# Expert blocks: rows by a transposing load, the output bias as a matmul, one addition later

**Trace summary.** How to read it: one execution, slowest core, us unless ns; L and a number is a source line. 1 busy time by engine, 2 the same in 40 slices (tenths; PEclk the granted TensorE clock), 3 DMA queues, 4 the chain that set the end, 5 groups by cost and what they waited for, 6 DMA issues and landing times.

```text
span 603.4 us, 17873 instructions
## 1 busy us (share of the span) xinstructions
PE 507.4 (84%) x4818; PEld 394.2 (65%) x4819; DVE 497.5 (82%) x1507; ACT 396.0 (66%) x938; POOL 345.3 (57%) x370
## 2 busy tenths in 40 slices
PE   1788887888888888656779999999999999889883
PEld 1555655655655655424668888888888888566652
DVE  2389888888788887778358999999999999679997
ACT  2677676667666765448366666767676766668771
POOL 5222888787878887567116666666666677700000
PEclk9999899899999998768899999999999999989998
DMA  8465665555555653533322333323323222089922
GB/s 266 145 202 171 189 182 178 178 186 181 174 174 183 188 195 127 154 123 111 102 59 83 89 89 88 85 83 86 88 84 88 88 74 74 18 272 273 282 82 71
DMA packets 86229, 83.88 MB, mean 139 GB/s; under 512 B 8412, under 2 KB 66418, under 8 KB 86194
## 3 DMA queue, kind: packets, MB, share of 16 engines
q1 hardware_dynamic: 77266, 65.78, 35.9%
q0 software_dynamic: 8928, 17.67, 8.8%
HBM read 52.73 MB, written 27.41 MB: 133 GB/s over the span
## 4 chain that ended last, share of the span: by engine, by line
PE 42%; DVE 18%; issue 13%; POOL 12%; ACT 8%; DMA 3%; ACTq 1%; SPq 1%; DVEq 1%; POOLq 0%
PE ps L1270 8%; POOL expert_rows L441 7%; PE ps L1106 5%; PE ps L1254 5%; PE ps L1256 4%; PE ps L1255 4%; PE ps L1273 4%; DVE x_all L984 3%; DVE h_lo L871 2%; PE ps L1243 2%; POOL rs L424 2%; PE ps L1074 2%; ACT h_hi L545 2%; DVE work L658 1%; DVE work L648 1%
## 5 line engine op out<-in xcount | busy, mean ns | idle before, releaser
L462 POOL DMA_INDIRECT expert_out<-y_sb,dest x142 | 148.6, 1046 | 91.1 <-issue 60.8
L441 POOL DMA_INDIRECT expert_rows<-xr,idx x128 | 136.0, 1063 | 52.3 <-issue 36.8
L609 ACT ACTIVATE adj_sb<-ps,b 128x256 f32<-128x256 f32 x284 | 111.2, 474 | 66.6 <-PE ps L1256 62.5
L1270 PE MATMUL ps<-w,h_hi 128*128 x568 | 97.4, 273 | 2.3 <-DVE h_lo L1006 1.6
L1006 DVE TENSOR_TENSOR h_lo<-adj_sb,h_hi 128x1024 f16<-128x1024 f32 x71 | 87.6, 1234 | 2.5
L1254 PE MATMUL ps<-xb,w 128*128 128x256 f16 x284 | 77.8, 274 | 3.8 <-ACT adj_sb L609 0.7
L1273 PE MATMUL ps<-w,h_lo 128*128 x568 | 78.2, 219 | 0.0
L1256 PE MATMUL ps<-xb,w 128*128 128x256 f16 x284 | 77.5, 273 | 0.0
L1255 PE MATMUL ps<-xb,w 128*128 128x256 f16 x284 | 77.5, 273 | 0.0
L1133 PE MATMUL ps<-work 128*128 128x128 f32 x512 | 63.0, 283 | 1.7 <-issue 1.4
L1106 PE MATMUL ps<-w_gnn,work 128*128 128x384 f32 x128 | 63.0, 577 | 0.6 <-DVE work L690 0.6
(11 more groups left out here) (165 smaller groups left out, 1204.4 us busy)
## 6 DMA issues: line engine op xcount, KB each, us to landing
adj_sb<-in_adj_dram SPq DMA_DIRECT2D x16, 1024.0 KB, 5.6
rows_sb<-expert_rows SPq DMA_DIRECT2D x71, 130.0 KB
work<-in_x_dram SPq DMA_DIRECT2D x32, 256.0 KB, 2.8
work<-expert_out SPq DMA_DIRECT2D x16, 512.0 KB, 5.1
x_all<-work SPq DMA_DIRECT2D x16, 256.0 KB
xn_t<-xc SPq DMA_DIRECT2D x16, 256.0 KB
xcb<-xn_t SPq DMA_DIRECT2D x16, 256.0 KB, 3.2
out_dram<-x_all SPq DMA_DIRECT2D x16, 256.0 KB, 2.3
```

Of the source, the lines that this page charges most:

```text
L441: pool.indirect_dma_start(rows, bass.IndirectOffsetOnAxis(ap=idx[:, p, j:j + 1], axis=0), xr[:, p, j % T].bitcast(I32), None).then_inc(sca ...
L462: pool.indirect_dma_start(ytok, bass.IndirectOffsetOnAxis(ap=dest[:, 2 * k + h:2 * k + h + 1], axis=0), y_sb[:, k % SAVES, h], None, bound ...
L609: last = act.activation(h_sb[:, q, c, 0:BLK], ps[:, 2 * q + c // 2, (c % 2) * BLK:(c % 2 + 1) * BLK], ACT.Gelu, bias=b1[:, bass.ds(e * FC ...
L1270: pe.matmul(ps[:, 4 + q, 2 * s * D:2 * (s + 1) * D], h_hi[:, q, c, s * P:(s + 1) * P], w, start=(c == 0 and s == 0), stop=False)
```

**Old kernel.**

| | before |
|---|---|
| median of 3 runs | 603.45 us |
| profiled execution, its own time | 605.16 us |
| its span in the trace | 603.4 us |
| TensorE busy | 507.4 us (84%) |
| VectorE busy | 497.5 us (82%) |
| ScalarE busy | 396.0 us (66%) |
| GpSimd busy | 345.3 us (57%) |
| DMA engines, hardware queue / software queue | 35.9% / 8.8% of the span |

**Reference program.**

```python
x = x + gnn(layernorm(x), adj)
# ffn, on xl = layernorm(x): B, S, D, F, E, K = 8, 1024, 128, 512, 8, 2 (16 * 512 tokens in all)
shared = gelu(xl @ W1s + b1s) @ W2s + b2s
topw, topi = top_k(softmax(xl @ Wr), 2);  topw = topw / sum(topw)
h = gelu(einsum('bsd,edf->bsef', xl, W1p) + b1p)
priv = einsum('bsef,efd->bsed', h, W2p) + b2p
out = x + shared + einsum('bsed,bse->bsd', priv, mask)      # mask: topw at topi, else 0
```

**Patch.**

- A block's rows no longer come in by rows. A transposing DMA writes the 256 x 256 fp16 values of a block straight into `xb`, which has four buffers in place of two, and a second, small DMA brings the metadata (8 bytes a row). TensorE's transposes and ScalarE's copy from PSUM are gone.
- The output bias is kept as an fp16 high and low row in partitions 0 and 32; `pick` holds ones in these two rows and zeros elsewhere. One matmul a block adds it to one half of the output in PSUM. VectorE prepares the two rows once, in the second step of the graph layer.
- ScalarE copies that half to `y_half`; VectorE does one addition, of the other half from PSUM and `y_half`, and does it for block k-2 behind the split of block k, where it was block k-1.
- TensorE's loop turns once in four blocks where it was two, and unpacks six expert numbers from one word where it was four.

```diff
+AHEAD = 4
...
-        b2 = sb("b2", [P, E, D])
-        b2s_bc = sb("b2s_bc", [P, D])
+        b2 = sb("b2", [P // 2, E, D])
+        b2s_bc = sb("b2s_bc", [P // 2, D])
+        b2_rows = sb("b2_rows", [P // 2, E, D], F16)
+        pick = sb("pick", [P // 2, P], F16)
...
-        tab_four = sb("tab_four", [P, NK], I32)
-        t_ef = sb("t_ef", [P, NK + 4])
-        t_pair = sb("t_pair", [P, NK + 2])
+        tab_six = sb("tab_six", [P, NK], I32)
+        t_ef = sb("t_ef", [P, NK + 6])
+        t_pair = sb("t_pair", [P, NK + 4])
+        t_four = sb("t_four", [P, NK])
...
-        rows_sb = sb("rows_sb", [P, 2, 2, RW], F16)
-        rows_meta = rows_sb[:, :, :, 2 * D:RW].bitcast(F32)
-        xb = sb("xb", [P, 2, 2, BLK], F16)
+        rows_meta = sb("rows_meta", [P, 2, 2, META // 2])
+        xb = sb("xb", [P, AHEAD, 2, BLK], F16)
...
+            rows16 = rows.bitcast(F16)
+
+            def block_in(k, r):
                 row = sp.value_load(tab_row[0:1, bass.ds(k, 1)], min_val=0, max_val=PADROW)
-                if not first:
-                    sp.wait_ge(rows_turned, k - 1)
+                if not known(k) or k >= 2:
                     sp.wait_ge(dest_made, k - 1)
-                sp.dma_start(rows_sb[:, q].bitcast(I32), rows[bass.ds(row, BLK), :].rearrange("(s p) c -> p s c", p=P)).then_inc(rows_in[q], 16)
-
-            for k in range(2):
-                block_in(k, k, True)
+                sp.dma_start(rows_meta[:, r % 2].bitcast(I32), rows[bass.ds(row, BLK), D:D + META // 2].rearrange("(s p) c -> p s c", p=P)).then_inc(meta_in[r % 2], 16)
+                if not known(k) or k >= AHEAD:
+                    sp.wait_ge(up_done, 2 * (k - AHEAD + 1))
+                sp.dma_start_transpose(xb[:, r], rows16[bass.ds(row, BLK), 0:2 * D]).then_inc(rows_in[r], 16)
+
+            for k in range(AHEAD):
+                block_in(k, k)
             for b in range(4, EARLY + XCB):
                 xc_in(b)
-            with sp.Fori(1, NK // 2) as half:
-                for q in range(2):
-                    block_in(2 * half + q, q, False)
-            for k in range(NK // 2 * 2, NK):
-                block_in(k, k % 2, False)
+            with sp.Fori(1, NK // AHEAD) as turn:
+                for r in range(AHEAD):
+                    block_in(AHEAD * turn + r, r)
+            for k in range(NK // AHEAD * AHEAD, NK):
+                block_in(k, k % AHEAD)
...
-            def xb_to_sbuf(k, q, first):
-                act.wait_ge(rows_turned, k + 1)
+            def half_y(k, q, first):
+                act.wait_ge(down_done, k + 1)
                 if not first:
-                    act.wait_ge(up_done, 2 * (k - 1))
-                act.activation(xb[:, q].rearrange("p h s -> p (h s)"), ps[:, 6 + q].bitcast(F16)[:, 0:2 * BLK], ACT.Copy).then_inc(xb_out, 1)
-
-            xb_to_sbuf(0, 0, True)
-            xb_to_sbuf(1, 1, True)
-            for k in range(2):
-                gelu(k, k, True)
-                xb_to_sbuf(k + 2, k, False)
-            with act.Fori(1, NK // 2 - 1) as half:
+                    act.wait_ge(y_done, k - 1)
+                act.activation(y_half[:, q], ps[:, 4 + q].rearrange("p (s h d) -> p s h d", s=2, h=2)[:, :, 1], ACT.Copy).then_inc(y_part, 1)
+
+            for k in range(4):
+                gelu(k, k % 2, k < 2)
+                if k >= 2:
+                    half_y(k - 2, k % 2, True)
+            with act.Fori(2, NK // 2) as half:
                 for q in range(2):
                     gelu(2 * half + q, q, False)
-                    xb_to_sbuf(2 * half + q + 2, q, False)
-            for k in range(2 * (NK // 2 - 1), NK):
+                    half_y(2 * half + q - 2, q, False)
+            for k in range(NK // 2 * 2, NK):
                 gelu(k, k % 2, False)
-                if k + 2 < NK:
-                    xb_to_sbuf(k + 2, k % 2, False)
+                half_y(k - 2, k % 2, False)
+            for k in range(NK - 2, NK):
+                half_y(k, k % 2, False)
...
+                dve.wait_ge(tables, TABLES - 2)
+                dve.scalar_tensor_tensor(out=t_four[:], in0=t_pair[:, 2:NK + 2], scalar=float(E * E), in1=t_pair[:, 0:NK],
+                                         op0=ALU.mult, op1=ALU.add).then_inc(tables, 1)
...
+                dve.wait_ge(setup_v, 4)
+                dve.tensor_copy(b2_rows[:], b2[:]).then_inc(setup_v, 1)
+                dve.wait_ge(setup_v, 5)
+                dve.memset(pick[:], 0.0).then_inc(pick_made, 1)
+                dve.wait_ge(pick_made, 1)
+                dve.memset(pick[0:1, :], 1.0)
+                dve.memset(pick[P // 4:P // 4 + 1, :], 1.0).then_inc(pick_made, 1)
+                low = slice(P // 4, P // 2)
+                dve.tensor_tensor(b2_rows[low], b2[low], b2_rows[low], ALU.subtract).then_inc(setup_v, 1)
 
...
             def destinations(k, turn, q):
-                dve.wait_ge(rows_in[q], 16 * (turn + 1))
+                dve.wait_ge(meta_in[q], 16 * (turn + 1))
                 dve.scalar_tensor_tensor(out=dest[:, bass.ds(2 * k, 2)], in0=rows_meta[:, q, :, 1], scalar=t_ef[:, bass.ds(k, 1)],
                                          in1=rows_meta[:, q, :, 0], op0=ALU.is_equal, op1=ALU.add).then_inc(dest_made, 1)
 
             def y_to_sbuf(k, turn, r, q):
-                e = dve.value_load(tab_e[0:1, bass.ds(k, 1)], min_val=0, max_val=E - 1)
-                dve.wait_ge(down_done, k + 1)
+                dve.wait_ge(y_part, k + 1)
                 if not (known(k) and k < SAVES):
                     dve.wait_ge(y_saved[r], 16 * 2 * turn)
                 o = ps[:, 4 + q].rearrange("p (s h d) -> p s h d", s=2, h=2)
-                dve.tensor_tensor(y_half[:, q], o[:, :, 1], b2[:, bass.ds(e, 1), :].to_broadcast([P, 2, D]), ALU.add).then_inc(y_part, 1)
-                dve.wait_ge(y_part, k + 1)
                 dve.tensor_tensor(y_sb[:, r], o[:, :, 0], y_half[:, q], ALU.add).then_inc(y_done, 1)
 
             def block(k):
@@ -1025,24 +1041,25 @@
                 if k + 4 < NK:
                     destinations(k + 4, (k + 4) // 2, k % 2)
                 split(k, k % 2, k < 2)
-                if k:
-                    y_to_sbuf(k - 1, (k - 1) // SAVES, (k - 1) % SAVES, (k - 1) % 2)
+                if k >= 2:
+                    y_to_sbuf(k - 2, (k - 2) // SAVES, (k - 2) % SAVES, k % 2)
 
             dve.wait_ge(tables, TABLES)
             for k in range(4):
                 destinations(k, k // 2, k % 2)
-            for k in range(SAVES + 1):
+            for k in range(SAVES + 2):
                 block(k)
-            turns = (NK - 4) // SAVES
+            turns = (NK - 6) // SAVES
             with dve.Fori(1, turns) as turn:
                 for i in range(SAVES):
-                    k = SAVES * turn + i + 1
-                    destinations(k + 4, 2 * turn + (i + 5) // 2, (i + 1) % 2)
-                    split(k, (i + 1) % 2, False)
-                    y_to_sbuf(k - 1, turn, i, i % 2)
-            for k in range(SAVES * turns + 1, NK):
+                    k = SAVES * turn + i + 2
+                    destinations(k + 4, 2 * turn + (i + 6) // 2, i % 2)
+                    split(k, i % 2, False)
+                    y_to_sbuf(k - 2, turn, i, i % 2)
...
-            def turn_rows(k, turn, q, first):
-                pe.wait_ge(rows_in[q], 16 * (turn + 1))
-                if not first:
-                    pe.wait_ge(xb_out, k - 1)
-                for h in range(2):
-                    for t in range(BLK // P):
-                        last = pe.transpose(ps[:, 6 + q].bitcast(F16)[:, h * BLK + t * P:h * BLK + (t + 1) * P],
-                                            rows_sb[:, q, t, h * D:(h + 1) * D], ident16[:])
-                last.then_inc(rows_turned, 1)
-
-            def up(e, k, q, first):
-                pe.wait_ge(xb_out, k + 1)
-                if not first:
+            def up(e, k, turn, r):
+                q = r % 2
+                pe.wait_ge(rows_in[r], 16 * (turn + 1))
+                if not known(k) or k >= 2:
                     pe.wait_ge(h_done, 2 * (k - 1))
                 for c in range(FC):
                     o = ps[:, 2 * q + c // 2, (c % 2) * BLK:(c % 2 + 1) * BLK]
                     hi, lo = (w1[:, bass.ds(e, 1), h, c * P:(c + 1) * P].rearrange("p a f -> p (a f)") for h in range(2))
-                    pe.matmul(o, hi, xb[:, q, 0], start=True, stop=False)
-                    pe.matmul(o, hi, xb[:, q, 1], start=False, stop=False)
-                    last = pe.matmul(o, lo, xb[:, q, 0], start=False, stop=True)
+                    pe.matmul(o, hi, xb[:, r, 0], start=True, stop=False)
+                    pe.matmul(o, hi, xb[:, r, 1], start=False, stop=False)
+                    last = pe.matmul(o, lo, xb[:, r, 0], start=False, stop=True)
                     if c % 2:
                         last.then_inc(up_done, 1)
 
@@ -1269,33 +1279,28 @@
                     for s in range(BLK // P):
```

(97 more changed lines are left out.)

**Estimate beforehand.** The prediction took TensorE to set the pace of the expert stage, with VectorE level beside it. Its sum was 603.45 - 7.8 (TensorE's blocks) - 2.5 (loop turns) + 1.5 (bias preparation), about 594.6 us, range 589.5 to 604.0.

**Effect.** The edit cost 1.8% of the run time.

| | before | after |
|---|---|---|
| median (4 runs each) | 603.53 us | 614.56 us |
| lowest to highest | 603.23 to 603.71 | 612.91 to 616.29 |
| profiled execution, its own time | 605.16 us | 616.29 us |
| its span in the trace | 603.4 us | 614.1 us |
| TensorE / VectorE / ScalarE busy | 507.4 / 497.5 / 396.0 us | 513.0 / 474.3 / 388.9 us |

The kernel got slower: ratio after to before 1.0181, 95% interval 1.014 to 1.0223. The prediction was 594.6 us with a range up to 604.0.

What follows compares the result with a forecast made beforehand.

Steps and rivals of the forecast that it cites:

- TensorE sets the pace of the expert blocks: Expert stage: TensorE sets the pace at 2.96 us a block, busy 79.27 of 80 us, with VectorE level beside it.
- Four transposes go, 0.22 us a block: TensorE, expert blocks: each block loses its four transposes, 0.22 us of the chain.
- A bias matmul comes, 0.11 us: TensorE, expert blocks: each block gains one bias matmul of 256 columns, priced at 0.11 us like two 128-column matmuls.
- The loop turning half as often gives back about 2.5 us: TensorE's expert loop: 17 turns fewer at about 0.23 us empty are 4 us, 2.5 kept because a turn unpacks six numbers.
- a block takes about 2.82 us: Expert stage: the new block was to take about 2.82 us.
- VectorE falls to about 2.5 us a block: VectorE, expert blocks: it loses the addition of L1019, 0.42 us a block, and falls to about 2.5 us.
- ScalarE's copy takes about 0.45 us: ScalarE, expert blocks: it swaps a 0.61 us copy for a PSUM copy of about 0.45 us.
- Scatters still clear a block of 2.82 us, barely: Expert stage: two scatters a block at 1.05 us, about 0.3 us between them, need 2.7 us, within the new block.
- Late bias preparation, 1.5 us to the end: Preparing the bias rows adds about 2 us of VectorE early, with perhaps 1.5 us reaching the end.
- VectorE's addition two blocks later costs nothing on the way: Expert blocks: down(k) waits for the addition, but TensorE's four products between outlast roughly 4 us of ScalarE and VectorE work.
- The strongest way to the slow side: Expert stage: transposing loads longer than a block set the pace at 3.1 us a block; kernel ends near 613 us.

**Why the prediction was wrong.**

**The main cause of the measured outcome is the bias matmul's 64-row weights.** The prediction gave the new bias matmul 0.11 us a block, by its 256 columns. It takes 0.32 us: two neighbouring pairs that need 0.33 us alone need 0.65 us with it. The weights of all neighbours have 128 rows; those of the bias have 64. Elsewhere a weight load starts up to 0.11 us ahead of its matmul; this load starts with its own matmul (405.92 and 405.93 us), and so does the next one behind it (406.13 and 406.14). With these weights filled up with zeros to 128 rows and the bias rows stored in all 128 partitions, and nothing else changed in the expert blocks, the pairs take 0.44 us with the bias between them and the blocks go from 3.03 to 2.81 us each. The kernel goes from 1.8% slower than before to level with it (ratio 0.9965, interval 0.9921 to 1.001), some 13 us. The Trainium skill, "TensorEngine Tiling (Array Packing)", section Key Properties, says that changing the tiling mode drains TensorE. The trace agrees, if 64-row weights among 128-row ones are such a change: the weight loader sat idle for 0.21 us before the bias weights, as a mean of 71 blocks, and not at all once they had 128 rows. The rows show this wait and name no mode.

Point by point:

- *TensorE sets the pace of the expert blocks, so its sum counts.* Right. After the change TensorE was busy 78.87 us of 80 in mid-stage, and with 0.21 us a block taken from it the blocks came 0.22 us faster.
- *Four transposes go, 0.22 us a block.* Right; they went. *A bias matmul comes, 0.11 us.* This is the term that was mis-sized: 0.32. Instead of a gain of 0.11 us a block there was a loss of 0.10.
- *The loop turning half as often gives back about 2.5 us; a block takes about 2.82 us.* This term held. The loop turned 16 times where it was 32, so 16 turns fewer and not 17, and a turn left the weight loads idle 0.32 us (4.5 us in 14 waits, 340 to 500 us) where it was 0.23 (6.2 in 27). That is 0.115 us a block before and 0.080 after, 2.4 us over 71. With the bias operands at full height a block took 2.78 us in mid-stage.
- *VectorE falls to about 2.5 us a block, ScalarE's copy takes about 0.45 us.* VectorE was busy 65.03 us in 26.5 blocks, 2.45 each; the copy took 0.38 us. Neither was on the way.
- *Scatters still clear a block of 2.82 us, barely.* It held at that pace and perhaps not below: without any bias matmul the blocks also took 2.78 us in mid-stage and the kernel 602.17 us, though TensorE then had idle time. Two scatters at 1.084 us and two pauses of 0.305 make 2.78 us; that they are the limit is argued, not shown, for at the end of the stage they needed 2.57 us a block.
- *The start of the stage was not in the sum.* From the end of the shared expert's part to the first split passed 8.0 us before and 12.6 after, 4.6 us. The change moved four loads of 256 KB from 292.7 to 307 us, ahead of the metadata that the first split waits for in VectorE's order. With the loads back in their old place the wait was 9.8 us, 2.8 less. That the kernel's time fell with it is likely and not clear of the noise: 614.56 to 611.02 us, with two intervals that overlap, and in the two traces the stretch from the end of the shared part to the end of the kernel is the same (312.5 and 312.4 us); with the full-height bias in both kernels, the same move went with 603.14 to 599.24 us and with 4.1 us less in that stretch. The remaining 1.8 us are, by the trace, metadata loads that follow one another behind transposing loads.
- *Late bias preparation, 1.5 us to the end.* It can't be told from the traces: the shared expert's part ended at 301.20 us before and 301.63 after, but this point moved by 5 us between the traces of the variants. *VectorE's addition two blocks later costs nothing on the way:* held within the stage, but at its end 1.3 us were added between the last split and the last addition, which the sum did not have.
- *The strongest way to the slow side: the transposing load takes longer than a block and sets a pace of 3.1 us.* The time came out near the 613 us given for it, for another reason. With the same transposing loads and the full-height bias the blocks went at 2.8 us. Its issue took 1.21 us a block. A plain load in its place was not tried.

With the two misses put right the prediction's sum comes close to the measured time: 594.6 + 70 x 0.21 + 4.6 = 613.9 us, against 614.56. Some of this closeness is luck: the sum keeps the 1.5 us that no trace shows, and lacks the 1.9 us that came behind the last split. With both edits made (full-height bias, old order of loads) the kernel took 599.24 us, ratio 0.9941, interval 0.9909 to 0.9973; the 4.7 us above the forecast remain unexplained.

**What to carry to other kernels.**

Price a small matmul by its place in the stream, not by its columns: here one whose weights had another height than its neighbours' lost the overlap of load and matmul on both sides, 0.21 us each time, more than the 0.11 us it computes; with its weights filled up with zeros to the common height it took 0.11 us. When a change gives loads more buffers, read the whole order of the issuing queue again: a prefetch loop that grew from two to four blocks pulled a wait of 6.3 us in front of unrelated loads that had been hidden. A shorter stage is worth only the distance to the next limit, so take two prices from the profile, of the engine that sets the pace and of the one behind it.

**What the runs showed of the hardware.**

- The bias matmul in 64 rows took 0.32 us of TensorE's stream, in 128 rows 0.11 us, with the same columns and the same number of instructions.
- TensorE's granted clock fell where the late start left it idle. It had no matmul from 308.4 to 315.6 us (7.24 us); it was granted 0.55 of full speed from 312 to 316 us and 0.60 from 316 to 320, where the kernel before had 1.00. With the full-height bias, which starts as late, it was 0.50 from 312 to 316 us, the lower of the two levels (1.2 of 2.4 GHz). The first downward product began at 315.61 and took 2.97 us to the next upward one, where a later one takes 1.64, 1.3 us more of TensorE. In the changed kernel this didn't show in the pace (3.03 us a block in the first ten and later); with the full-height bias the first ten blocks took 3.11 us each and the later ones 2.78.
- The transposing load of 128 KB held its issuing queue 1.21 us, against 0.38 us for the plain load of the same rows before; queued transposing loads thus space out the small loads between them.
- Moving 256 rows of 520 bytes as 256 small pieces of metadata and a transposing load raised the DMA engines' busy share in mid-stage from 30% to 38% at the same 84 to 87 GB/s, and the packets under 512 bytes in the whole run from 8,412 to 65,213.
